# The head of a pairwise bilinear kernel: three pairs run by halves of the contraction, five more one kind of term at a time

## The edit

The first three pairs all use field 0, and are now run in the order of the halves of the contraction: half 0 of pairs 0, 1 and 2, then half 1 of the three. Their weights are loaded in six pieces of 128 KB, in that order, between and behind the two halves of field 0; VectorE splits them in that order. Pairs 3 to 7 take one kind of term at a time (hi*hi, lo*hi, hi*lo), each behind the wait for its own operand. VectorE now makes field 1's `lo` part behind the product of pair 0, and no longer between the splits of pairs 2 and 3. The bias is loaded ahead of pair 5's weight. The pairs from 8 on are computed as before.

```diff
--- before.py
+++ after.py
@@ -42,8 +42,12 @@
 
 
 
+
 HEAD = RAW_SLOTS
-W_PIECES = [(0, 1, slice(k, k + 1)) for k in range(HALVES)] + [(n, n + 1, ALL) for n in range(1, HEAD)]
+K_PAIRS = 3
+W_PIECES = [(n, n + 1, slice(k, k + 1)) for k in range(HALVES) for n in range(K_PAIRS)]
+K_PIECES = len(W_PIECES)
+W_PIECES += [(n, n + 1, ALL) for n in range(K_PAIRS, HEAD)]
 HEAD_PIECES = len(W_PIECES)
 W_PIECES += [(n, n + DUO, ALL) for n in range(HEAD, N, DUO)]
 W_PIECES_DONE = [max(m for m, (a, b, _) in enumerate(W_PIECES) if a <= n < b) + 1 for n in range(N)]
@@ -57,8 +61,8 @@
 
 
 
-FIRST_LOADS = [(False, 1), (False, 2), (True, 1), (False, 3), (False, 4), (True, 2), (False, 5)]
-SECOND_LOADS = [(True, 3), (False, 6), (False, 7)]
+FIRST_LOADS = [(True, 1), (False, 3), (False, 4), (True, 2)]
+SECOND_LOADS = [(False, 5), (True, 3), (False, 6), (False, 7)]
 W_LOADS = [(first - 1, False, m) for m, (first, _, _) in enumerate(W_PIECES) if first >= HEAD]
 X_LOADS = [(min(FIRST_USE[j] + 1, FIRST_AS_ROW[j] - 1 if j < FIELDS - 1 else N), True, j)
            for j in range(HEAD_ROWS, FIELDS)]
@@ -81,7 +85,7 @@
 def w_splits(n):
 
     return [m for m, (first, _, _) in enumerate(W_PIECES)
-            if (0 < first < SPLIT_LEAD if n is None else first - SPLIT_LEAD == n)]
+            if (K_PAIRS <= first < SPLIT_LEAD if n is None else first - SPLIT_LEAD == n)]
 
 
 def x_splits(n):
@@ -154,7 +158,7 @@
         @block.sync
         def _(sp):
             def load_pair(n):
-                sp.dma_start(w_raw[:, n], w_head[n - 1]).then_inc(head_w_loaded[n + HALVES - 1], 16)
+                sp.dma_start(w_raw[:, n], w_head[n - K_PAIRS]).then_inc(head_w_loaded[K_PIECES + n - K_PAIRS], 16)
 
             def load_duo(m):
                 first, end, k = W_PIECES[m]
@@ -179,8 +183,11 @@
                 sp.dma_start(out[OUT_INDEX[n], :, halves, rows], result[:, slot, halves, rows]
                              ).then_inc(stored[slot], 16)
 
+
             for k in range(HALVES):
                 sp.dma_start(x_raw[:, 0, k], x_first[k]).then_inc(first_field_loaded[k], 16)
+                for n in range(1 - k, K_PAIRS):
+                    sp.dma_start(w_raw[:, n, k], w_first[k, n]).then_inc(head_w_loaded[k * K_PAIRS + n], 16)
             for is_field, index in FIRST_LOADS:
                 load_field(index) if is_field else load_pair(index)
             sp.dma_start(bias_sb[:], bias).then_inc(bias_loaded, 16)
@@ -239,16 +246,14 @@
                 nc.vector.tensor_tensor(x_lo[:, slot], x_raw[:, row], x_hi[:, slot].bitcast(F32),
                                         ALU.subtract).then_inc(x_split, 1)
 
-            for k in range(HALVES):
-                make_w_hi(k)
-                make_w_lo(k)
-                make_first_x_lo(k)
+            for m in range(K_PIECES):
+                make_w_hi(m)
+                make_w_lo(m)
+                if m % K_PAIRS == 0:
+                    make_first_x_lo(m // K_PAIRS)
             for m in w_splits(None):
                 make_w_hi(m)
                 make_w_lo(m)
-                if m == VECTOR_PIECES - 2:
-                    for row in x_splits(None):
-                        make_x_lo(row)
 
             for u, (n, halves, rows) in enumerate(UNITS):
                 _, j = WALK[n]
@@ -262,6 +267,9 @@
                                         x_raw[:, j, halves, rows], ALU.mult).then_inc(multiplied, 1)
                 if halves.start > 0:
                     continue
+                if n == 0:
+                    for row in x_splits(None):
+                        make_x_lo(row)
                 for row in x_splits(n):
                     if row >= HEAD_ROWS:
                         make_x_hi(row)
@@ -316,30 +324,52 @@
 
             for k in range(HALVES):
                 first, last = k == 0, k == HALVES - 1
-                pe.wait_ge(first_x_hi_made, k + 1)
-                pe.wait_ge(w_hi_made, k + 1)
-                for half in range(HALVES):
-                    products(0, half, k, [(w_hi, x_hi)], first, False)
-                pe.wait_ge(vector_w_split, k + 1)
-                for half in range(HALVES):
-                    products(0, half, k, [(w_lo, x_hi)], False, False)
-                pe.wait_ge(first_x_split, k + 1)
-                for half in range(HALVES):
-                    done = products(0, half, k, [(w_hi, x_lo)], False, last)
-            done.then_inc(summed, 1)
-
-            for u, (n, halves, rows) in enumerate(ALL_UNITS[1:], 1):
+                for n in range(K_PAIRS):
+                    m = k * K_PAIRS + n
+                    pe.wait_ge(first_x_hi_made, k + 1)
+                    pe.wait_ge(w_hi_made, m + 1)
+                    for half in range(HALVES):
+                        products(n, half, k, [(w_hi, x_hi)], first, False)
+                    pe.wait_ge(vector_w_split, m + 1)
+                    for half in range(HALVES):
+                        products(n, half, k, [(w_lo, x_hi)], False, False)
+                    pe.wait_ge(first_x_split, k + 1)
+                    for half in range(HALVES):
+                        done = products(n, half, k, [(w_hi, x_lo)], False, last)
+                    if last:
+                        done.then_inc(summed, 1)
+
+            for u, (n, halves, rows) in enumerate(ALL_UNITS[K_PAIRS:], K_PAIRS):
                 row = WALK[n][0]
-                if row > 0 and n == FIRST_AS_ROW[row] and halves.start == 0:
-                    pe.wait_ge(x_split, row)
-                if halves.start == 0 and W_PIECES_DONE[n] != W_PIECES_DONE[n - 1]:
-                    wait_w_split(pe, n)
                 if u >= PSUM_SLOTS:
                     pe.wait_ge(multiplied, u - PSUM_SLOTS + 1)
-                for half in range(halves.start, halves.stop):
-                    for k in range(HALVES):
-                        done = products(u, half, k, [(w_lo, x_hi), (w_hi, x_lo), (w_hi, x_hi)],
-                                        k == 0, k == HALVES - 1)
+                new_row = row > 0 and n == FIRST_AS_ROW[row] and halves.start == 0
+                if n < HEAD:
+
+                    pe.wait_ge(w_hi_made, W_PIECES_DONE[n])
+                    if new_row and row < HEAD_ROWS:
+                        pe.wait_ge(head_x_hi_made, row)
+                    for half in range(HALVES):
+                        for k in range(HALVES):
+                            products(u, half, k, [(w_hi, x_hi)], k == 0, False)
+                    wait_w_split(pe, n)
+                    for half in range(HALVES):
+                        for k in range(HALVES):
+                            products(u, half, k, [(w_lo, x_hi)], False, False)
+                    if new_row:
+                        pe.wait_ge(x_split, row)
+                    for half in range(HALVES):
+                        for k in range(HALVES):
+                            done = products(u, half, k, [(w_hi, x_lo)], False, k == HALVES - 1)
+                else:
+                    if new_row:
+                        pe.wait_ge(x_split, row)
+                    if halves.start == 0 and W_PIECES_DONE[n] != W_PIECES_DONE[n - 1]:
+                        wait_w_split(pe, n)
+                    for half in range(halves.start, halves.stop):
+                        for k in range(HALVES):
+                            done = products(u, half, k, [(w_lo, x_hi), (w_hi, x_lo), (w_hi, x_hi)],
+                                            k == 0, k == HALVES - 1)
                 done.then_inc(summed, 1)
 
         @block.scalar
@@ -351,8 +381,7 @@
                 made.then_inc(head_x_hi_made, 1)
 
 
-            for k in range(HALVES):
-                act.dma_start(w_raw[:, 0, k], w_first[k]).then_inc(head_w_loaded[k], 16)
+            act.dma_start(w_raw[:, 0, 0], w_first[0, 0]).then_inc(head_w_loaded[0], 16)
 
 
             nc.scalar.activation(table[:], nc.const_aps.tensor(0.0, [P, 1], F32), ACT_IDENTITY)
@@ -389,8 +418,8 @@
     nc = bass.Bass("TRN2", target_bir_lowering=False)
     x_first = nc.dram_tensor("x_first", (HALVES, P, ROWS), F32, kind="ExternalInput").ap()
     x = nc.dram_tensor("x", (FIELDS - 1, P, HALVES, ROWS), F32, kind="ExternalInput").ap()
-    w_first = nc.dram_tensor("w_first", (HALVES, P, EMBED), F32, kind="ExternalInput").ap()
-    w_head = nc.dram_tensor("w_head", (HEAD - 1, P, HALVES, EMBED), F32, kind="ExternalInput").ap()
+    w_first = nc.dram_tensor("w_first", (HALVES, K_PAIRS, P, EMBED), F32, kind="ExternalInput").ap()
+    w_head = nc.dram_tensor("w_head", (HEAD - K_PAIRS, P, HALVES, EMBED), F32, kind="ExternalInput").ap()
     weight = nc.dram_tensor("weight", ((N - HEAD) // DUO, P, DUO, HALVES, EMBED), F32, kind="ExternalInput").ap()
     bias = nc.dram_tensor("bias", (P, N, HALVES), F32, kind="ExternalInput").ap()
     out = nc.dram_tensor("out", (N, P, HALVES, ROWS), F32, kind="ExternalOutput").ap()
@@ -410,7 +439,8 @@
     w = np.asarray(L0_rec_weight)[OUT_INDEX].reshape(N, HALVES, P, EMBED)
```

(3 more changed lines are left out.)

## The program it belongs to

```python
row_idx, col_idx = np.triu_indices(16, k=1)            # 120 pairs of fields
p = emb_inputs[:, row_idx]                             # (4096, 120, 256) float32
q = emb_inputs[:, col_idx]
out = jnp.einsum('bpe,pef->bpf', p, weight) * q + bias # weight (120, 256, 256), bias (120, 256)
```

## Baseline

| what | before |
|---|---|
| time, median of 3 runs | 341.73 us (341.59 to 343.35) |
| the profiled execution, its own time | 341.77 us |
| its span, slowest core | 340.2 us (cores: 338.4 to 340.2) |
| TensorE busy | 332.0 us, 98% of the span |
| VectorE, ScalarE, GpSimd busy | 215.2, 165.7, 145.2 us |
| DMA | 103.20 MB, mean 303 GB/s |
| chain that ended last | PE 93%, DMA 3%, VectorE 1%, issue 1% |

### One profiled run, no edit

The page is one execution under the profiler, slowest core; times in us unless marked ns, Lnnn a source line. Parts: engine busy times, 40 slices in busy tenths (PEclk is TensorE's granted clock), DMA queues, the critical chain, the costliest instruction groups (busy, mean ns, idle before and its releaser), DMA issues.

```text
span 340.2 us, 4767 instructions; the slowest of 8 cores (338.4 to 340.2 us)
## 1 busy us (share of the span) xinstructions
PE 332.0 (98%) x1465; PEld 272.5 (80%) x1465; DVE 215.2 (63%) x222; ACT 165.7 (49%) x249; POOL 145.2 (43%) x64
## 2 busy tenths in 40 slices
PE   7899999999999999999999999999999999999994
PEld 4678888888888888888888888888888888888884
DVE  2699767667555655555565655557575676777794
ACT  3166644454545444544545444455444455545444
POOL 0045464552535435353544535354435525353520
PEclk9999999999999999999999999999999999999999
DMA  6999999999999999999999999999999999989546
GB/s 169 302 334 317 302 329 303 343 294 350 306 339 305 337 319 306 337 314 338 316 324 323 331 334 308 329 301 331 299 295 298 313 325 263 306 268 292 201 183 248
DMA packets 29689, 103.20 MB, mean 303 GB/s; under 512 B 3296, under 2 KB 3936, under 8 KB 29664
## 3 DMA queue, kind: packets, MB, share of 16 engines
q1 hardware_dynamic: 29232, 102.50, 95.8%
q10 hardware_dynamic: 432, 0.39, 0.4%
HBM read 39.97 MB, written 62.91 MB: 302 GB/s over the span
## 4 chain that ended last, share of the span: by engine, by line
PE 93%; DMA 3%; DVE 1%; issue 1%; SPq 0%; ACT 0%; DVEq 0%; ACTq 0%
PE xw L307 93%; DMA x_raw<-x 3%; ACT x_hi L350 0%; DVE chunk_product L278 0%; SPq L157 0%; SPq L183 0%; DVE w_lo L221 0%; DVE product L260 0%; DVE w_hi L215 0%; DVE result L284 0%; DVE x_lo L239 0%; DVEq L283 0%; DVEq L280 0%; DVEq L282 0%; DVEq L259 0%
## 5 line engine op out<-in xcount | busy, mean ns | idle before, releaser
L376 ACT ACTIVATE result<-product,bias_sb 128x512 f32<-128x512 f32 x239 | 159.9, 717 | 160.3 <-DMA out<-result 85.8
L293 POOL TENSOR_TENSOR w_lo<-w_raw,w_hi 128x1024 fp32r<-128x1024 f32 (+1 forms) x60 | 145.0, 2416 | 181.8 <-DVE w_hi L215 181.8
L260 DVE TENSOR_TENSOR product<-xw,x_raw 128x1024 f32<-128x1024 f32 (+1 forms) x121 | 146.4, 1210 | 110.4 <-PE xw L307 72.1
L307 PE MATMUL xw<-x_hi,w_lo 128*128 128x512 f32 (+1 forms) x482 | 187.3, 389 | 1.3 <-DVE w_lo L221 1.2
L307 PE MATMUL xw<-x_hi,w_hi 128*128 128x512 f32 (+1 forms) x482 | 186.9, 389 | 1.4 <-DVE w_hi L215 0.8
L307 PE MATMUL xw<-x_lo,w_hi 128*128 128x512 f32 (+1 forms) x482 | 186.9, 388 | 0.0
L307 PEld LDWEIGHTS xw<-x_hi,w_lo 128*128 128x128 f32 x482 | 90.4, 188 | 21.6 <-issue 3.2
L307 PEld LDWEIGHTS xw<-x_hi,w_hi 128*128 128x128 f32 x482 | 90.3, 188 | 20.5 <-issue 2.1
L307 PEld LDWEIGHTS xw<-x_lo,w_hi 128*128 128x128 f32 x482 | 90.4, 188 | 18.9 <-issue 0.3
L215 DVE CAST w_hi<-w_raw 128x1024 fp32r<-128x1024 f32 (+2 forms) x65 | 42.6, 656 | 6.8 <-DMA w_raw<-w_first 6.1
L239 DVE TENSOR_TENSOR x_lo<-x_raw,x_hi 128x1024 fp32r<-128x1024 f32 x14 | 18.6, 1328 | 3.7 <-ACT x_hi L350 3.2
(11 more groups left out here) (4 smaller groups left out, 0.5 us busy)
## 6 DMA issues: line engine op xcount, KB each, us to landing
out<-result SPq DMA_DIRECT2D x118, 512.0 KB, 14.0
w_raw<-weight SPq DMA_DIRECT2D x56, 512.0 KB, 14.4
x_raw<-x SPq DMA_DIRECT2D x15, 512.0 KB, 14.6
w_raw<-w_head SPq DMA_DIRECT2D x7, 256.0 KB, 10.2
out<-result SPq DMA_DIRECT2D x3, 256.0 KB, 3.7
x_raw<-x_first SPq DMA_DIRECT2D x2, 256.0 KB, 4.3
w_raw<-w_first ACTq DMA_DIRECT2D x2, 128.0 KB, 4.8
out<-result SPq DMA_DIRECT2D x1, 128.0 KB, 3.0
```

The lines of the kernel that those rows point to most:

```text
L260: nc.vector.tensor_tensor(product[:, u % PRODUCT_SLOTS, halves, rows], xw[:, u % PSUM_SLOTS, halves, rows], x_raw[:, j, halves, rows], ALU ...
L293: nc.gpsimd.tensor_tensor(w_lo[:, split, k], w_raw[:, raw, k], w_hi[:, split, k].bitcast(F32), ALU.subtract).then_inc(w_split, 1)
L307: done = nc.tensor.matmul(xw[:, u % PSUM_SLOTS, half, rows], w[:, n % WEIGHT_SLOTS, k, f], xs[:, row, k, rows], start=start and t == 0, st ...
L376: added = nc.scalar.activation(result[:, u % RESULT_SLOTS, half, rows], product[:, u % PRODUCT_SLOTS, half, rows], ACT_IDENTITY, bias=bias ...
```

## Timing with the edit

New time over old: 1.0545, so slower.

| what | before | after |
|---|---|---|
| time, median | 342.01 us (6 runs, 340.94 to 343.35) | 360.79 us (6 runs, 360.41 to 378.92) |
| ratio | 1 | 1.0545, 95% interval 1.052 to 1.057 |
| profiled execution, its own time | 341.77 us | 360.57 us |
| its cores | 338.4 to 340.2 us | 337.5 to 359.0 us |

A forecast was written before the change was run, and what follows sets the result against it. TensorE was taken to bound the kernel, with 3.5 us lost in head holes; earlier pairs 0 to 3, less 1.2 us given back for field 1's lo part, gain 1.6 to 1.7 us, giving 340.1 us, range 339.3 to 341.3.

The forecast's parts named there:

- Time won at the head moves the end one for one: From 60 to 330 us TensorE is always busy, 0.226 us a matmul, so head gains shorten the whole if stores and loads keep up.
- The strongest way to the other side: stores and loads set the pace, and the time stays at 341.6 us: Behind the head, DMA at 309 GB/s and 0.98 share makes TensorE wait later, leaving 341.6 us; no separate chance given.
- A slowdown: Whole kernel: the outcome of a time slower by over 0.5%, given a chance of 0.04.
- Pairs 0 to 2 end near 14.0 and pair 3 starts near 14.2 us: In the head, running by halves ends pairs 0 to 2 near 14.0 instead of 15.9; pair 3 starts near 14.2, not 16.65.
- The lo part of field 1, now behind the product, costs 1.2 us: In pair 3, field 1's lo part is ready about 17.2 us, after other terms end at 16.0, giving back 1.2 us.
- Pair 5 starts near 20.9 instead of 22.58 us, and the sum is 1.6 to 1.7 us: At the end of the head, pair 3 ends near 18.1, pair 5 starts near 20.9 us; net gain 1.6 to 1.7 us.
- 340.1 us: Whole kernel: predicted time, range 339.3 to 341.3; chance 0.46 of faster by over 0.5%, 0.5 of within 0.5%.

## Afterwards

### Why the prediction was wrong

**The main cause of the outcome** is a fall of TensorE's granted clock from 1.00 to 0.81 (of 2.4 GHz) on pairs of cores, from about 10.6 to 173.6 us. A core that falls makes 192 matmuls of 128x512 in 50 us instead of 223, which by estimate costs 163 x (1 - 192/223) = 22.7 us. Its span was 358.1 to 359.0 us, where the two cores that kept their clock in the same execution took 338.2 and 337.5 us. That is 20 to 21.5 us apart and not 22.7. A part of the difference is that one of the two undisturbed cores waited 0.40 us for field 1's lo part, which the slow ones didn't, and that the other made its first matmuls at half pace and had made 14 by 10.5 us, where the slowest core had made 21; the rest is not settled. In three sets of runs of the changed kernel 21 of 24, 10 of 24 and 7 of 16 core pairs fell, in 15 of 16 executions at least one, and the slowest core sets the time. Of the kernel before, 4 of 184 core pairs fell, in two executions of 391.78 and 375.44 us.

**What sets it off**, as far as the one chip shows on which it was tested, is the new head of the first three pairs, by two of its traits together. With TensorE made to wait once, for 0.3 to 1.3 us, ahead of half 0 of pair 1, and nothing else changed, 0 of 16 core pairs fell and the kernel took 339.92 us. With no hole put back, but the terms of the half pairs of pairs 1 and 2 in turn (lo times hi, hi times lo, hi times hi) instead of two matmuls of a kind at a time, also 0 of 16, and 339.56 us, beside 7 of 16 of the changed kernel on the same chip. That version kept the changed loads and splits, so these are not enough to lower the clock. Each of the three kernels had four executions: a pair fell in three of the changed kernel's four and in none of the other eight. The new order of pairs 3 to 7 alone gave 0 of 40 and 341.83 us. The old head with its holes filled by other matmuls on real data gave 3 of 36. What in the order of the terms matters (how often the moving operand changes, its data, or the slightly lower count, 169 against 180 matmuls of all eight cores from 5 to 10.5 us) is not settled. One result speaks against the new head of three pairs as enough by itself: with pairs 3 to 7 put back to the old order, only 8 of 40 core pairs fell, and in the one trace near 21 us, although its first 14 us have the same instructions as the changed kernel. It ran on a chip where no run of the changed kernel is on record, so whether the chip or something else made the difference stays open.

The Trainium skill (TensorE: Matmul & The Clock Gate, "Seeing it yourself") names a peak-current limiter that sets the clock to 13/16, that is 1.95 GHz, once a third core of a die runs dense matmuls. The level agrees with the 0.81 of these traces. It puts the limit on the whole die, and for as long as the load lasts. The traces show otherwise: cores 2 and 3 kept 1.00 while cores 0 and 1 of their die had 0.81, and the clock came back at about 173.6 us under the same load. That current is the cause here is the page's explanation; no run measured a current.

**The prediction, point by point.**

- *Time won at the head moves the end one for one.* This step failed. It took 0.226 us for a matmul from a stretch of the kernel before and used it for the kernel after, where on six cores it was 50/192 = 0.260 us for 163 us. The clock was in the same row, at 1.00, and the prediction read it as fixed.
- *The strongest way to the other side: stores and loads set the pace, and the time stays at 341.6 us.* Wrong rival. An undisturbed core made 223 matmuls in 50 us with DMA at 323 GB/s, above the 309 GB/s that the prediction feared as a limit, and so did a core of the version with the terms in turn, where all eight cores kept the clock (223 matmuls, 324 GB/s). A slowdown was given 0.04, and none of its ways was the clock.
- *Pairs 0 to 2 end near 14.0 and pair 3 starts near 14.2 us.* Right on one undisturbed core, 14.09 us. On the other it was 16.00 us, as TensorE made its first matmuls there at half pace, which the prediction didn't foresee.
- *The lo part of field 1, now behind the product, costs 1.2 us.* Too large: TensorE waited 0.40 us for it on the core of the 14.09, up to 0.74 us on others, and not at all on some. The step assumed pair 3's weight to be split by 14.8 us and the lo part to be ready at 17.2; on that core the product of pair 0 began at 13.97 us and the lo part was ready at 16.32 us.
- *Pair 5 starts near 20.9 instead of 22.58 us, and the sum is 1.6 to 1.7 us.* The gain was a little larger: pair 5 started at 20.25 us on the one undisturbed core (at 21.44 us on the one with the slow start), and with the terms in turn at 19.88 us on core 7, which in the kernel before is the core of the 22.58 us. Before, that core was the latest of eight (pair 5 starts at 20.88 to 22.58 us, spans 338.4 to 340.2 us); with the terms in turn all eight spans lie between 336.8 and 337.9 us, so the slowest gains most.
- *340.1 us.* Without the fall the changed kernel took 339.28 us (the one execution of 16 in which no core pair fell), and with the terms in turn it took 339.56 us, ratio 0.9918 (0.9892 to 0.9944). The gain that the prediction worked out was there, some 2.4 us (341.95 against 339.56) where it said 1.6; a part of the surplus is the wait for field 1's lo part, which was sized too large. The fall of the clock took that back and some 19 us more, to 360.79 us.

### What to carry to other kernels

Before the holes of TensorE are closed at the start of a kernel on all cores, remember that the granted clock of the old profile belongs to the old profile: read it per core after the change, and look first at whether cores fall in pairs while others get faster. Where they do, keep the new order of the work and try another order of the single matmuls, or one short hole; here either turned 5.5% slower into 0.7 to 0.8% faster, on the one chip and in the four executions that each had. One execution is not enough to tell, as the number of core pairs that fall differs from one execution to the next and between sets of them.

### What the runs showed of the hardware

- Granted clock 0.81 came in pairs of cores, within about 0.5 us of each other. It lasted about 159 to 163 us in four traces, whether it began near 10 us or near 21 us, and ended with TensorE as busy as before. Not every execution fits one such stretch: one of the changed kernel had four cores at a mean clock of 0.85 and 375.5 to 377.4 us, and the two of the kernel before had mean clocks of 0.82 to 0.84 and of 0.87 and 0.95.
- At 0.81 a core made 192 matmuls of 128x512 in 50 us instead of 223, 14% fewer at a clock 19% lower.
- At the start of a kernel the clock in a row and the pace of the matmuls can disagree. Core 2 of the changed kernel has 1.00 from 4 to 10.5 us, but until about 10 us two of its matmuls start every 0.85 us, the pace that the version with the long hole had at a recorded 0.50.
- A longer hole lowers the clock in another way. With TensorE idle for 3.35 us ahead of pair 1, it went to 0.50 (1.2 GHz) for some microseconds behind it, and that version was 0.5% slower than before instead of faster. In the version with pairs 3 to 7 put back, the same came with waits of 2.51 to 3.67 us on three cores, while another core that waited 2.45 us had 1.00 behind its wait.
- With one hole of 0.3 to 1.3 us on each core neither fall came: all eight cores of that profile had a mean clock of 0.996 to 1.000.
